# A graph network layer: edge counts scattered into two tables in turn instead of one

**Profile.** How to read it: one execution, slowest core, us unless ns; L and a number is a source line. 1 busy time by engine, 2 the same in 40 slices (tenths; PEclk the granted TensorE clock), 3 DMA queues, 4 the chain that set the end, 5 groups by cost and what they waited for, 6 DMA issues and landing times.

```text
span 538.3 us, 7501 instructions
## 1 busy us (share of the span) xinstructions
PE 438.6 (81%) x2604; PEld 411.6 (76%) x2604; DVE 358.9 (67%) x770; ACT 256.9 (48%) x568; POOL 220.4 (41%) x183
## 2 busy tenths in 40 slices
PE   4999999999999949999999999779999960000294
PEld 3999888999999948999998888769999950000283
DVE  4897677875444286888888856775787771018757
ACT  4555443553334315766666641445666650004952
POOL 6121123554444474344434331354657777720000
PEclk9999999999999969999999999998999995555598
DMA  8699833245344333222222249711020000045002
GB/s 283 234 197 348 367 119 119 80 142 171 119 134 140 127 97 80 60 40 40 40 41 39 40 87 397 260 0 1 0 45 2 1 1 1 2 143 209 1 2 117
DMA packets 25071, 58.22 MB, mean 108 GB/s; under 512 B 12624, under 2 KB 13264, under 8 KB 24528
## 3 DMA queue, kind: packets, MB, share of 16 engines
q1 hardware_dynamic: 13616, 54.70, 30.1%
q0 software_dynamic: 11424, 3.12, 6.1%
HBM read 49.58 MB, written 8.22 MB: 107 GB/s over the span
## 4 chain that ended last, share of the span: by engine, by line
DMA 37%; POOL 12%; issue 8%; DVE 4%; PE 3%; ACT 2%; SPq 0%; DVEq 0%; POOLq 0%
DMA tab_count<-same,idx 35%; POOL tab_score L483 10%; ACT p L657 1%; POOL xn L462 1%; PE psum L1296 1%; DMA sc<-tab_score 1%; DVE m L990 1%; DVE sc L988 1%; DVE stats L892 1%; DVE xn L891 1%; PE psum L1054 1%; DMA tab_score<-score_e,self_idx 1%; PE psum L1056 0%; PE psum L1055 0%; ACT p L664 0%
## 5 line engine op out<-in xcount | busy, mean ns | idle before, releaser
L470 POOL DMA_INDIRECT tab_count<-same,idx x51 | 88.1, 1727 | 114.1 <-DMA tab_count<-same,idx 114.0
L450 POOL DMA_INDIRECT tab_mask<-wedge,idx x51 | 55.6, 1090 | 105.9 <-DMA tab_mask<-wedge,idx 91.3
L710 DVE TENSOR_TENSOR w_lo<-w_raw,w_hi 128x1024 fp32r<-128x1024 f32 x55 | 67.8, 1234 | 21.2 <-ACT w_hi L495 20.9
L1266 PE MATMUL psum<-lr_hi,onehot 128*128 128x260 f32 x306 | 73.6, 284 | 0.0
L1267 PE MATMUL psum<-lr_lo,onehot 128*128 128x260 f32 x306 | 73.5, 282 | 0.0
L1054 PE MATMUL psum<-xT_hi,w_hi 128*128 128x384 f32 x192 | 67.0, 349 | 7.8 <-DVE w_lo L751 6.6
L1055 PE MATMUL psum<-xT_lo,w_hi 128*128 128x384 f32 x192 | 65.8, 343 | 0.0
L1056 PE MATMUL psum<-xT_hi,w_lo 128*128 128x384 f32 x192 | 65.8, 343 | 0.0
L1296 PE MATMUL psum<-ident,p 128*128 128x128 f32 x36 | 7.1, 382 | 69.2 <-ACT p L664 69.2
L495 ACT ACTIVATE w_hi<-w_raw 128x1024 fp32r<-128x1024 f32 x55 | 57.7, 1051 | 9.9 <-DMA w_raw<-in_w_stream 6.2
L483 POOL DMA_INDIRECT tab_score<-score_e,idx x51 | 53.8, 1055 | 18.7 <-issue 18.7
(11 more groups left out here) (201 smaller groups left out, 1076.3 us busy)
## 6 DMA issues: line engine op xcount, KB each, us to landing
w_raw<-in_w_stream SPq DMA_DIRECT2D x60, 512.0 KB, 3.5
tab_score<-far SPq DMA_DIRECT2D x2, 2304.0 KB, 14.8
src_row<-in_srcL SPq DMA_DIRECT2D x1, 3264.0 KB, 12.5
dst_row<-in_dstL SPq DMA_DIRECT2D x1, 3264.0 KB, 19.8
sc<-tab_score SPq DMA_DIRECT2D x4, 768.0 KB, 9.5
xT_raw<-in_xT SPq DMA_DIRECT2D x4, 384.0 KB, 5.1
xn<-in_x SPq DMA_DIRECT2D x1, 1536.0 KB, 15.6
sc<-tab_score SPq DMA_DIRECT2D x4, 384.0 KB, 4.6
```

The source lines that it names most:

```text
L450: eng.indirect_dma_start(tab_mask[i], bass.IndirectOffsetOnAxis(ap=idx0[:, t:t + 1].bitcast(U32), axis=0), wedge[:, t:t + 1], None).then_i ...
L470: eng.indirect_dma_start(tab_count, bass.IndirectOffsetOnAxis(ap=idx1[:, t:t + 1].bitcast(U32), axis=0), same[:, t:t + 1], None, compute_o ...
L710: eng.tensor_tensor(w_slot(w_lo, wo_lo, down_lo, g), w_raw[:, g % RAW, :], w_slot(w_hi, wo_hi, down_hi, g).bitcast(F32), ALU.subtract).the ...
L1266: eng.matmul(b, hot, lr_hi[:, r, s, :], start=(n == 0), stop=False)
```

**Starting point.**

- time, median of 3: 525.07 us (524.73 to 530.53)
- span of the profiled execution: 538.3 us
- TensorE, VectorE, ScalarE, GpSimd busy: 81%, 67%, 48%, 41% of the span
- chain that ended last: count scatters' DMA: 35% of the span
- the same chain: score scatters on GpSimd (L483): 10%
- idle of GpSimd before L470, for the DMA of L470: 114.0 us
- TensorE busy from 398 to 440 us, from 440 to 478 us: 40.89 us, 0.00 us

**Computes.**

```python
N, H, D = 384, 16, 64          # layer 0; 1024 features in and out
q, k, v = x @ wq.T + bq, x @ wk.T + bk, x @ wv.T + bv
q2, k2, v2 = heads(q @ wiq.T + biq), heads(k @ wik.T + bik), heads(v @ wiv.T + biv)
mask = full((N, N), -inf); mask[src, dst] = softplus(w)[edge_type - 1]   # the diagonal is filled
x = layernorm(x + softmax(q2 @ k2.T / 8 + mask) @ v2 @ wo.T + bo)

h = rmsnorm(x) @ W_down                                  # layer 1; 4 heads of 64
loop = arange(N); src, dst = [src, loop], [dst, loop]    # every node gets a loop edge
xl, xr = h @ Wl, h @ Wr
e = einsum('ehd,hd->eh', leaky_relu(xl[src] + xr[dst], 0.2), att)
p = exp(e - segment_max(e, dst)[dst])
alpha = p / (segment_sum(p, dst)[dst] + 1e-16)
x = layernorm(x + segment_sum(alpha * xl[src], dst) @ W_up)
```

**Modification.** The count table becomes two. The first starts from the identity as before, the second from zeros (a new memset on GpSimd and a second fill). Tile t goes to table t % 2 and waits only for the scatter two tiles earlier. The first table is then loaded into `count`, and the second is added to it by an accumulating load that waits for the first.

```diff
+        no_count = at("no_count", 124 * K, [P, NT, N], F32)
...
                 if g == V2_ + 2:
+                    eng.wait_ge(far_ready, 1)
                     eng.wait_ge(consts, 3)
-                    eng.dma_start(tab_count[0:NN, :].rearrange("(r p m) o -> p r (m o)", p=P, m=N), diag[:]) \
-                       .then_inc(count_filled, 16)
-                    eng.dma_start(tab_count[NN:NN + P, :], diag[:, 0, 0:1]).then_inc(count_filled, 16)
+                    for tab, start in zip(tab_count, (diag, no_count)):
+                        eng.dma_start(tab[0:NN, :].rearrange("(r p m) o -> p r (m o)", p=P, m=N), start[:]) \
+                           .then_inc(count_filled, 16)
+                        eng.dma_start(tab[NN:NN + P, :], start[:, 0, 0:1]).then_inc(count_filled, 16)
...
+            eng.memset(no_count[:], 0.0)
             eng.memset(far[:, NN // P:], FAR).then_inc(far_ready, 1)
...
             for t in range(ET):
-                if t >= 1:
-                    eng.wait_ge(count_put, 16 * t)
-                eng.indirect_dma_start(tab_count, bass.IndirectOffsetOnAxis(ap=idx1[:, t:t + 1].bitcast(U32), axis=0),
-                                       same[:, t:t + 1], None, compute_op=ALU.add).then_inc(count_put, 16)
-            eng.wait_ge(count_put, 16 * ET)
-            eng.dma_start(count[:], tab_count[0:NN, :].rearrange("(r p m) o -> p r (m o)", p=P, m=N)) \
+                if t >= 2:
+                    eng.wait_ge(count_put[t % 2], 16 * (t // 2))
+                eng.indirect_dma_start(tab_count[t % 2], bass.IndirectOffsetOnAxis(ap=idx1[:, t:t + 1].bitcast(U32), axis=0),
+                                       same[:, t:t + 1], None, compute_op=ALU.add).then_inc(count_put[t % 2], 16)
+            for i in range(2):
+                eng.wait_ge(count_put[i], 16 * ((ET + 1 - i) // 2))
+            eng.wait_ge(count_filled, 64)
+            eng.dma_start(count[:], tab_count[0][0:NN, :].rearrange("(r p m) o -> p r (m o)", p=P, m=N)) \
                .then_inc(count_loaded, 16)
+            eng.wait_ge(count_loaded, 16)
+            eng.dma_start(count[:], tab_count[1][0:NN, :].rearrange("(r p m) o -> p r (m o)", p=P, m=N),
+                          accum_op=ALU.add).then_inc(count_loaded, 16)
...
-            eng.wait_ge(count_loaded, 16)
+            eng.wait_ge(count_loaded, 32)
```

More of the change, by code:

```diff
@@ L88, in gnn @@
         tab_mask = [nc.dram_tensor(f"tab_mask{i}", [NN + P, 1], F32, kind="Internal").ap() for i in range(2)]
-        tab_count = nc.dram_tensor("tab_count", [NN + P, 1], F32, kind="Internal").ap()
+        tab_count = [nc.dram_tensor(f"tab_count{i}", [NN + P, 1], F32, kind="Internal").ap() for i in range(2)]
         tab_score = [nc.dram_tensor(f"tab_score{i}", [NN + P, H1], F32, kind="Internal").ap() for i in range(2)]
@@ L236, in gnn @@
         mask_put = [sem(f"mask_put{i}") for i in range(2)]
-        count_put = sem("count_put")
+        count_put = [sem(f"count_put{i}") for i in range(2)]
         mask_loaded = sem("mask_loaded")
@@ L463, in _ @@
             ins.then_inc(xb_ready, 1)
-            eng.wait_ge(count_filled, 32)
+            eng.wait_ge(count_filled, 64)
             eng.wait_ge(same_ready, EG)
             for t in range(ET):
-                if t >= 1:
-                    eng.wait_ge(count_put, 16 * t)
-                eng.indirect_dma_start(tab_count, bass.IndirectOffsetOnAxis(ap=idx1[:, t:t + 1].bitcast(U32), axis=0),
-                                       same[:, t:t + 1], None, compute_op=ALU.add).then_inc(count_put, 16)
-            eng.wait_ge(count_put, 16 * ET)
-            eng.dma_start(count[:], tab_count[0:NN, :].rearrange("(r p m) o -> p r (m o)", p=P, m=N)) \
+                if t >= 2:
[4 more added lines that the diff above has]
+                eng.wait_ge(count_put[i], 16 * ((ET + 1 - i) // 2))
+            eng.wait_ge(count_filled, 64)
+            eng.dma_start(count[:], tab_count[0][0:NN, :].rearrange("(r p m) o -> p r (m o)", p=P, m=N)) \
                .then_inc(count_loaded, 16)
+            eng.wait_ge(count_loaded, 16)
+            eng.dma_start(count[:], tab_count[1][0:NN, :].rearrange("(r p m) o -> p r (m o)", p=P, m=N),
+                          accum_op=ALU.add).then_inc(count_loaded, 16)
             eng.wait_ge(score_filled, 32)
```

**Outcome.** Run time went down by 4.2%.

The changed kernel took 507.17 us (median of 4 runs, 502.14 to 513.61). The kernel before, with one more run beside it, had a median of 527.8 us over four runs (524.73 to 530.54). The ratio is 0.9577, 95% interval 0.9483 to 0.9672: faster by 4.2%, where 494 us (489 to 500) and 5.9% had been forecast. Some executions of a kernel fall into a slower state, here the one of 513.61 us, and every ratio in this document is taken over the other runs alone.

The account below looks back on a forecast made before the run. GpSimd's queue was taken as the bound: counts end about 100 us earlier, but scores appear only from 367.8 us, so the score load moves 31 us: 525.07 - 31 = 494 us, 489 to 500 in eight cases of ten.

Parts of the forecast that it names:

- the shift: Score load and all behind it: forecast to move 31 us earlier, the last score scatter starting at 444.3 instead of 475.24 us.
- The main cause of the gain: GpSimd's count scatters: 4.0 us apiece, each awaiting the last's landing; two chains end near 295 us, about 100 earlier.
- The cap on the gain: Score scatters: groups of three scores appear every 4.3 us from 367.8 us, scatters just keep up, so 31 us are gained.
- 525.07 - 31 = 494: Kernel's end: the score load and all behind it move by 31 us, taken from 525.07 us, giving 494.
- Two terms: End of score stage: last scores stay at 441.3 us; the last group's third scatter starts at 444.3.
- the 3.0 us: Last score scatter: starts at 444.3 us, with VectorE's last scores at 441.3.
- The way to slower: Count scatters serialize in the memory path, a pair takes 8 us, the added load costs 6: 531 us; slower by over 2%, 0.02.
- the pace of 3.7 us per pair: Two count chains: GpSimd's work for both, twice 1.56 us and two gaps, 3.7 us; 26 pairs take about 100 us.
- Its bound for one chain: One count chain's pace per scatter: landing of 3.2 us and some 0.3 for the next issue.

**Why the prediction of 494 us was wrong: the shift of a long traced execution, taken from a short timed one.**

**The main cause of the gain, as forecast.** In the kernel before, 51 count scatters on GpSimd, each waiting for the landing of the one before, stood ahead of the score scatters: 199.5 us for work that needed 1.56 us of GpSimd each. With two chains the same scatters ended at 298 us instead of 393, before the first scores. Putting the single chain back, with both tables kept, gave 541.76 us, 2.1% over the kernel before; a single table with 25 of 51 scatters gave 506.77 us, and the changed kernel without any count scatter 504.08, against 507.17 for the change itself. So the gain comes from the chain of waits ending before the scores appear, and not from the number of tables.

**The cap on the gain, as forecast.** The prediction said that of about 100 us freed on GpSimd only 31 reach the end, because scores appear from 367.8 to 441.3 us and are scattered at about that pace. In the traces 94.9 us were freed (the last count scatter started at 298.2 us instead of 393.1) and the score load moved from 478.73 to 447.02 us, 31.7 us. That the 31 came out so closely is in part luck, as is told below.

**The step that failed: "525.07 - 31 = 494".** The 31 us were a difference of two positions in a traced execution whose span was 538.3 us; they were subtracted from a timed median of 525.07. In the trace's own terms the sum is 538.3 - 31 = 507.3, and the span after was 505.8. The changed kernel's end is set by positions that were read in the trace (last scores, scatter, score load and all behind them), and these do not shrink by the 13 us by which the timed base was shorter. The traced execution of the changed kernel was an ordinary one: a span of 505.8 us among 500.3 to 511.8 in eight runs, and a time of 507.58 us. That of the kernel before, with 538.3 us, was not: its 30 later runs have spans of 524.9 to 536.9 us.

The base was also low. With one more run the median of the kernel before was 527.8 us, and in three later sets of 13, 10 and 7 runs it was 531.63, 534.21 and 534.37. From 531.63 us the shift would have given 501, and 507.17 would have been missed by 6 instead of 13; the rest lies in the shift, and is taken up below. Beside a before of 534.37 us the changed kernel took 506.29, a gain of 28 us and near the forecast size; the first comparison, 527.8 to 507.17, shows 21. What is short in a 525 us execution stays open: no trace of one was had. The second trace of the kernel before (533.0 us) shows that its GpSimd chain can start 8.8 us earlier, 184.8 against 193.6, with the chain itself no shorter (203.5 us).

**Two terms were off and cancelled.** The forecast put the last scores where they were, at 441.3 us, and the last scatter 3.0 us behind them. The last scores came at 437.2 us, 4.1 earlier, and the last scatter started 6.3 us behind them. The first goes with a mask that landed earlier, as TensorE's waits show, before and after:

```profile
PE psum L1054 <- DVE a_lo L717: 6.9, 1, 6.9
```
```profile
PE psum L1065 <- DVE a_lo L727: 2.4, 1, 2.4
```

The wait is 4.5 us shorter; it varies from one execution to the next, and in a second trace of the changed kernel it was 0.8 us. For the second, GpSimd's waits in the changed kernel (total us, times, longest):

```profile
POOL tab_score L492 <- issue: 75.6, 50, 56.5
...
POOL tab_score L492 <- DVE score_e L974: 4.4, 3, 2.3
```

The wait of 56.5 us is the one for the first scores. Behind it GpSimd waited for scores only 3 times. It works through their stage almost without slack: the chain is on its scatters from 379.57 to 443.52 us. So at the end it runs behind: the last three scatters start at 440.81 us, 3.6 us after their scores, where the forecast had them start at once.

In a pair of traces without the long mask wait the two terms do not cancel. The kernel before traced again (span 533.0 us) had its last scores at 432.2 us and its last scatter at 470.2; the same working gives 470.2 - 435.2 = 35 us and an end at 498. The changed kernel traced again ended at 503.3 us, 5.3 later: its last scatter was 6.4 us behind the last scores and not 3.0, its last scores came at 435.0 and not 432.2, and what follows was 0.9 us shorter. So the 3.0 us are the mis-sized term of the shift: in the five traces whose counts were early, this distance measured 5.1 to 7.2. Why the scores came 2.8 us later is open.

**The way to slower did not come.** The prediction feared that two adding scatters in flight would serialize, with 531 us as the result. Landing took 3.1 us in the median, against 3.2 alone, and a scatter started every 2.2 us instead of 4.0. The Trainium skill ("DMA: Bandwidth & Descriptors", section "Anatomy of one DMA — SWDGE (gpsimd) path") puts a fixed cost of about 2.0 us on a DMA issued by GpSimd, most of it completion and not issue. The trace agrees for the plain score scatters, 2.1 us from issue to landing; the adding ones take a microsecond more.

The same page of the Trainium skill ("Rules for kernel authors") says that an accumulating DMA can lose an update if another lands on the same bytes in between, and that one has to wait for the earlier one's semaphore; that is what two tables get round. No run here shows such a loss.

**What to carry to other kernels.**

A chain of scatters that each wait for the last costs landings, not work; two destinations with a chain each nearly halved it here (108.7 us instead of 199.5), and the gain is capped by what appears next, here the scores. Subtract positions of a trace from that trace's own span, and look at how far its execution lies from the timed ones before the shift is put on a median. Take the base from more than three runs where runs differ by 1%: here the runs before lay up to 14 us apart (524.73 to 538.68), for a gain of 21 to 28. Where a queue can just keep up with what feeds it, allow for a backlog at its end: here 3.6 us.

**What the runs showed that was not expected.**

- The kernel before varies by 2.7% from run to run (524.73 to 538.68 us), the changed one by 2.3% (502.14 to 513.61), on a single core.
- An adding scatter of 128 single values holds GpSimd for 1.55 us in the median and lands after 3.1 to 3.3; a plain one of the scores, four values to a row, for 0.96 and 2.1. The adding chains did not reach the pace of 3.7 us per pair that the prediction worked out from such times: 2 x 2.2 = 4.4, with 14.9 us of waits in 12 places. Its bound for one chain took the median landing (3.2 + 0.3 = 3.5 us), where the single chain before had needed 4.0 per scatter.
- An accumulating load of 590 KB behind a plain one put 5 us on the path where it lay there (10.6 against 5.5 us from the last count scatter to the first score scatter, with two tables in one chain of waits), and none that shows where the counts were early.
